# Attention of a two-layer model: the same steps on five engines in another static order

**Profile.** One profiled execution on the slowest core, in us unless ns is written; L12 is line 12 of the kernel. 1 busy time (PEld: TensorE's weight loads), 2 busy tenths in 40 slices (PEclk: granted clock), 3 DMA queues, 4 the chain that ended last, 5 costly groups with the idle time before them and its releaser, 6 DMA issues.

```text
span 893.2 us, 22442 instructions; the slowest of 8 cores (881.6 to 893.2 us)
## 1 busy us (share of the span) xinstructions
PE 780.9 (87%) x8810; PEld 549.9 (62%) x8810; DVE 617.1 (69%) x994; ACT 567.8 (64%) x1265; POOL 519.1 (58%) x978
## 2 busy tenths in 40 slices
PE   6799999999989899774889989899888988889875
PEld 3474333333322788753677777787777877778665
DVE  1668887988750466556678778878678877785435
ACT  1204777788766244344788768788678877776532
POOL 8022443334451033348888888888888888885122
PEclk9988999999975999888899989989899999996999
DMA  7420011110000000031121111112211121101200
GB/s 206 136 83 20 18 30 34 35 36 10 9 3 10 4 1 1 6 110 42 39 55 56 55 61 52 37 36 62 60 61 32 32 62 61 43 3 38 71 1 12
DMA packets 42609, 38.48 MB, mean 43 GB/s; under 512 B 9668, under 2 KB 36804, under 8 KB 42504
## 3 DMA queue, kind: packets, MB, share of 16 engines
q1 hardware_dynamic: 42504, 37.05, 14.7%
HBM read 33.30 MB, written 2.36 MB: 40 GB/s over the span
## 4 chain that ended last, share of the span: by engine, by line
POOL 30%; PE 11%; ACT 8%; issue 5%; DVE 3%; POOLq 0%; DVEq 0%; ACTq 0%
POOL d_term L1501 11%; POOL d_inv L1508 10%; POOL d_rs L1516 4%; POOL d_dec L1459 3%; PE ps L1553 2%; ACT d_acc_kv L1753 2%; PE ps L1672 2%; PE ps L1693 1%; PE ps L1612 1%; ACT d_raw_v L1752 1%; ACT d_ad L1800 1%; PE ps L1685 1%; POOL d_og_l L1476 1%; ACT d_w_sb L1862 1%; DVE d_lane L1951 1%
## 5 line engine op out<-in xcount | busy, mean ns | idle before, releaser
L609 ACT ACTIVATE a_prob<-ps 128x512 f32<-128x512 f32 (+2 forms) x320 | 155.1, 568 | 89.3 <-PE ps L574 87.5
L634 DVE TENSOR_REDUCE a_mx<-ps 128x2 f32<-128x1024 f32 (+3 forms) x160 | 170.4, 1113 | 39.2 <-PE ps L556 32.2
L1553 PE MATMUL ps<-x1p,d_w_parts 128*128 128x512 f32 (+2 forms) x576 | 156.1, 397 | 8.8 <-ACT d_acc_kv L1753 7.1
L511 POOL TENSOR_SCALAR_AFFINE_SELECT a_prob<-a_prob 128x128 f32<-128x128 f32 (+1 forms) x192 | 60.0, 326 | 116.0 <-ACT a_prob L609 112.4
L1501 POOL TENSOR_TENSOR d_term<-d_lane,d_inv 128x24 f32<-128x24 f32 (+5 forms) x224 | 111.1, 496 | 15.3
L1553 PEld LDWEIGHTS ps<-x1p,d_w_parts 128*128 128x128 f32 x576 | 96.4, 200 | 24.1 <-ACT d_acc_kv L1753 9.0
L1508 POOL TENSOR_TENSOR d_inv<-d_inv,d_term 128x24 f32<-128x24 f32 (+5 forms) x224 | 101.0, 451 | 17.6
L588 PE MATMUL ps<-a_prob,a_v 128*32 128x512 f32 (+3 forms) x768 | 93.0, 562 | 0.9 <-ACT a_prob L609 0.9
L574 PE MATMUL ps<-q,k 51*128 51x512 bf16 (+2 forms) x320 | 87.3, 390 | 5.1 <-DMA q<-a_nparts 3.9
L550 PE MATMUL ps<-k,q 48*128 48x512 bf16 (+3 forms) x384 | 68.3, 345 | 7.8 <-DVE a_mx L634 7.1
L1912 DVE SCALAR_TENSOR_TENSOR d_acc_kv<-d_raw_k,d_par,d_acc_kv 128x1023 f32<-128x1023 f32 (+2 forms) x48 | 63.0, 1312 | 12.3 <-ACT d_acc_kv L1753 12.1
(11 more groups left out here) (253 smaller groups left out, 1766.3 us busy)
## 6 DMA issues: line engine op xcount, KB each, us to landing
d_wr<-in_dw SPq DMA_DIRECT2D x16, 512.0 KB, 3.7
d_abc<-scratch_alpha SPq DMA_DIRECT2D x16, 512.0 KB, 4.1
d_gb<-scratch_g SPq DMA_DIRECT2D x16, 128.0 KB, 3.4
d_wo<-in_wo SPq DMA_DIRECT2D x16, 128.0 KB
scratch_q<-p_parts SPq DMA_DIRECT2D x12, 128.0 KB, 2.4
q<-scratch_q SPq DMA_DIRECT2D x16, 96.0 KB
q<-a_nparts SPq DMA_DIRECT2D x96, 2.0 KB
x_tok<-in_x SPq DMA_DIRECT2D x2, 512.0 KB
```

What stands on the lines that cost most here:

```text
L609: inc(nc.scalar.activation(prob[:, y % PB, g:g + heads, off:], ps[:, PLACE["st", n, x], 0:heads * w].rearrange("p (h c) -> p h c", c=w), A ...
L634: inc(nc.vector.tensor_reduce(out, ps[:, bank:bank + 2, 0:heads * w].rearrange("p r (h c) -> p r h c", c=w), AX.X, ALU.max, negate=True), ...
L1553: last = nc.tensor.matmul(out, wp[g][:, k, i, :], xp[:, part, k, tokens], start=(k == 0 and j == 0), stop=(k == KE - 1 and j == 2))
```

**Timings so far.**

- three runs: 895.61, 898.24, 907.23 us
- profiled execution: 894.97 us, span 893.2 us on the slowest core
- busy share of the span: PE 87%, DVE 69%, ACT 64%, POOL 58%
- maxima, L634 DVE: 170.4 us, x160, 39.2 us idle before them
- exponentials, L609 ACT: 155.1 us in the costliest forms, x320, 89.3 us idle before them
- weights, L574 PE: 87.3 us, x320
- 180 to 210 us: PE busy 27.62 of 30.00 us, DVE 24.65, ACT 23.25, POOL 14.68

**Task.**

```python
q, k, v = rope(x @ Wq + bq), rope(x @ Wk + bk), x @ Wv + bv
att = jnp.einsum('bkgid,bkjd->bkgij', q, k) / scale          # 8 kv heads, 4 query heads each
att = jax.nn.softmax(jnp.where(causal, att, -jnp.inf), axis=-1)
y = jnp.einsum('bkgij,bkjd->bkgid', att, v)
x = layernorm(x + y @ Wo + bo)
```

**Modification.** The list of every engine is replaced. No step is added or taken away, and no function is changed; the walk of the lists, the buffers and the waits stay. The loop is also cut at another point, so letters move by one on some engines: what matters is which step stands before which. The lists of PE, DVE and POOL are shown below, and of ACT and SP only what differs.

```diff
     "PE": """
-        E.st.18 D.s1.10 E.st.19 E.st.20 E.pv.3 E.st.21 D.s1.11 E.st.22 E.st.23 D.s1.12 E.st.24 E.st.25 D.s1.13 E.st.26 E.st.27 D.s1.14 E.pv.4 D.s1.15
-        E.st.28 D.s1.16 E.st.29 E.st.30 E.pv.5 D.s1.17 E.st.31 E.st.32 E.st.33 D.s1.18 E.pv.6 D.s1.19 E.st.34 E.st.35 E.st.36 C.s1.0 E.pv.7 E.st.37
-        D.turn.1 E.st.38 E.st.39 E.pv.8 D.st.0 D.st.1 C.s1.1 D.st.2 E.pv.9 C.s1.2 D.st.3 D.st.4 D.st.5 C.s1.3 E.pv.10 D.st.6 C.s1.4 E.pv.11 D.st.7
-        D.st.8 C.s1.5 D.st.9 D.pv.0 D.st.10 C.s1.6 D.st.11 C.s1.7 D.st.12 D.st.13 D.st.14 D.pv.1 D.st.15 C.s1.8 D.st.16 D.pv.2 D.st.17 C.turn.0 C.s1.9""",
+        E.st.7 E.st.8 D.s1.5 E.st.9 E.st.10 D.s1.6 E.pv.0 D.turn.0 E.st.11 E.st.12 E.st.13 D.s1.7 D.s1.8 E.st.14 E.st.15 E.pv.1 E.st.16 E.st.17
+        D.s1.9 E.st.18 E.pv.2 E.st.19 D.s1.10 E.st.20 E.st.21 D.s1.11 E.st.22 E.st.23 E.pv.3 E.st.24 D.s1.12 E.st.25 D.s1.13 E.st.26 E.pv.4 E.st.27
+        E.st.28 D.s1.14 E.st.29 D.s1.15 E.st.30 E.st.31 D.s1.16 E.pv.5 E.st.32 E.st.33 E.st.34 D.s1.17 D.s1.18 E.pv.6 E.st.35 E.st.36 E.st.37
+        D.s1.19 E.pv.7 C.s1.0 E.st.38 E.st.39 C.s1.1 E.pv.8 D.st.0 C.s1.2 D.st.1 D.st.2 E.pv.9 D.turn.1 D.st.3 D.st.4 C.s1.3 D.st.5 C.s1.4 E.pv.10
+        E.pv.11 D.st.6""",
     "ACT": """
...
-        D.st.6 E.o.1 D.st.7 D.st.8 D.st.9 D.st.10""",
+        D.st.6 D.st.7 E.o.1 D.st.8 D.st.9 D.st.10 D.st.11""",
     "DVE": """
-        E.s1.1 E.s1.2 E.s1.3 E.s1.4 E.s1.5 E.s1.6 E.s1.7 E.s1.8 E.turn.0 E.s1.9 E.s1.10 E.s1.11 E.s1.12 E.s1.13 E.s1.14 E.s1.15 E.s1.16 E.s1.17
-        E.s1.18 E.s1.19 E.nm D.s1.0 E.turn.1""",
+        E.s1.9 E.s1.10 E.s1.11 E.s1.12 E.s1.13 E.s1.14 E.s1.15 E.s1.16 E.s1.17 E.s1.18 E.s1.19 E.nm D.s1.0 D.s1.1 D.s1.2 E.turn.1 D.s1.3 D.s1.4
+        D.s1.5 D.s1.6 D.turn.0 D.s1.7 D.s1.8""",
     "POOL": """
-        E.hide.1 E.hide.2 E.hide.3 E.hide.4 E.hide.5 E.hide.6 E.hide.7 E.hide.8 E.hide.9 E.hide.10 E.hide.11 E.hide.28 D.cut.0 E.hide.29 E.hide.30
-        E.hide.31 E.hide.32 D.v E.hide.33 E.hide.34 E.hide.35 E.hide.36 D.cut.1 E.hide.37 E.hide.38 E.hide.39 D.hide.0""",
+        E.hide.2 E.hide.3 E.hide.4 E.hide.5 E.hide.6 E.hide.7 E.hide.8 E.hide.9 E.hide.10 D.cut.0 E.hide.11 E.hide.28 E.hide.29 E.hide.30 E.hide.31
+        E.hide.32 E.hide.33 E.hide.34 D.v E.hide.35 E.hide.36 E.hide.37 E.hide.38 E.hide.39 D.hide.0 D.cut.1 D.hide.1""",
     "SP": """
-        D.rows.0 D.rows.1 E.move C.qk""",
+        B.rows.0 B.rows.1 C.move A.qk""",
```

More of the change, by code:

```diff
@@ L345 @@
+        D.s1.9 E.st.18 E.pv.2 E.st.19 D.s1.10 E.st.20 E.st.21 D.s1.11 E.st.22 E.st.23 E.pv.3 E.st.24 D.s1.12 E.st.25 D.s1.13 E.st.26 E.pv.4 E.st.27
+        E.st.28 D.s1.14 E.st.29 D.s1.15 E.st.30 E.st.31 D.s1.16 E.pv.5 E.st.32 E.st.33 E.st.34 D.s1.17 D.s1.18 E.pv.6 E.st.35 E.st.36 E.st.37
+        D.s1.19 E.pv.7 C.s1.0 E.st.38 E.st.39 C.s1.1 E.pv.8 D.st.0 C.s1.2 D.st.1 D.st.2 E.pv.9 D.turn.1 D.st.3 D.st.4 C.s1.3 D.st.5 C.s1.4 E.pv.10
+        E.pv.11 D.st.6""",
     "ACT": """
-        E.st.11 E.st.12 E.st.13 E.st.14 E.st.15 E.st.16 E.st.17 E.st.18 E.st.19 E.st.20 E.st.21 E.st.22 E.st.23 E.st.24 E.o.0 E.st.25 E.st.26 E.st.27
+        E.st.12 E.st.13 E.st.14 E.st.15 E.st.16 E.st.17 E.st.18 E.st.19 E.st.20 E.st.21 E.st.22 E.st.23 E.o.0 E.st.24 E.st.25 E.st.26 E.st.27
```

**Outcome.** New time over old: 1.0256, so slower.

The new order takes 922.01 us (median of 4 runs) against 898.75 us for the kernel before. The ratio is 1.0256, with a 95% interval from 1.0219 to 1.0293: clearly slower, and outside the predicted range. One of the four runs, 938.13 us, fell into a slower state of the chip, and the ratio goes by the fast runs alone. The profiled execution took 919.09 us, with a span of 917.4 us on its slowest core. The functions stand one line lower than before (L634 is now L635, L574 now L575).

The account below looks back on a forecast made before the run. The prediction took the vector engine as fullest, though not full, in attention's 26.05 us units. Per unit, 3.4 us new idle against 2.1 saved, less 0.8, gave 8 x 0.5 = 4 us more: 902 us, range 884 to 914.

Parts of the forecast that it names:

- VectorE is the fullest engine: Attention: its 20 maxima and three small steps take about 22 us of a 26.05 us unit; fullest, but not full.
- Moving the first cut ahead of mask 28 removes VectorE's hole at weights 0: Weights 0: first rows start up to 3.66 us earlier, the stall vanishes, saving 2.1 us x 8 units = 17 us.
- The late turn brings a new stall at weights 12: Weights 12: rows land 9.4 us after weights 0, wanted at 7.2; stall 2.2 us, vector engine idle about 3.4 us.
- The 8.3 us in that sum: Vector engine at weights 12: 8.3 us less 4.9 us of maxima and a copy gives about 3.4 us idle.
- A unit then takes about half a microsecond more: Attention unit: 3.4 us new idle against 2.1 saved, 0.8 taken back; 8 x 0.5 = 4 us more.
- 0.8 for shorter waits: Attention unit: 0.8 us taken back from the 1.3 us more, for shorter waits elsewhere.
- The strongest way to the other side: Second rows land in time or the stall is absorbed; the 17 us stay saved, about 881 us.

**Why the prediction was wrong.**

The main cause of the measured slowdown is the second turn, which the new order puts behind weights 2 and two further maxima. Its maxima then reach the operand of weights 12 by cut and DMA too late, by 2.36 to 2.74 us in six of the eight units and by 1.3 and 1.9 us in the first and last, and TensorE's clock falls to half with that hole. By the length of a unit the late rows cost 2.22 us and the half clock 2.97 us. With only this turn put back early the new order took 884.6 us; as it stands, 922.0 us. The loss of 37.4 us less the 14 us that the rest of the new order gives is the measured 23 us.

- **VectorE is the fullest engine: not by the trace.** From 180 to 210 us of the kernel before, TensorE's matmuls fill 27.62 of 30 us by the records and VectorE's work 24.65. A slower TensorE had nothing to hide in, and the prediction gave it no term.
- **Moving the first cut ahead of mask 28 removes VectorE's hole at weights 0: right in direction, wrong in size.** The prediction counted all of the 2.10 us that VectorE idles there, up to 17 us. Put alone into the old kernel, this move brought 898.3 to 886.5 us, but the hole only shrank to 1.65 us and a unit from 26.02 to 25.17 us. The row wait was 1.29 us on the weight loads but only 0.38 us on the matmuls, and part of the 12 us came from rarer half-clock stretches, for which the prediction had no term.
- **The late turn brings a new stall at weights 12: right.** From turn copy to release 7.4 us were forecast and 7.38 measured; a hole of 2.2 us was forecast, and TensorE's matmuls waited 2.36 us. VectorE was to idle 3.4 us there and did for 3.31 us. (The 8.3 us in that sum, from the copy to the next score tile, stand in it without their working; the trace has 205.84 - 197.37 = 8.47 us.)
- **A unit then takes about half a microsecond more: wrong, and the step that failed.** The sum put the steps behind the hole at their lengths in a stretch of the old trace at full clock, and had no term for the clock. In the new kernel the granted clock went from 1.00 to 0.50 at the hole, and at 204.76 us, for one, it stayed there through the next nine microseconds and more; its matmuls filled that stretch and yet fed VectorE too slowly. A unit took 29.67 us, against 26.02 before and about 26.5 forecast. With dummy matmuls in the hole, and the rows just as late, the clock stayed at 1.00, a unit took 26.70 us and the kernel 906.1 us, within the range and 4 us from the forecast. The missing term was thus the clock, 2.97 us a unit and 12 to 18 us of the kernel.
- **That the rest of the sum then nearly fits is in part luck.** It took 2.1 us off a unit for the first hole and 0.8 for shorter waits, and added 3.4 for the new one: 0.5 us more. Measured, the new order with its second turn early takes 26.02 - 24.48 = 1.54 us off a unit, and the late rows at full clock add 2.22 us: 0.68 us more. The gain was forecast 1.4 us too large and the cost 1.2 us, and the two errors nearly cancel.
- **The strongest way to the other side, the stall absorbed and 881 us: not what happened,** but it is close to what the new order gives with the turn early, 884.6 us.

The Trainium skill, "TensorE: Matmul & The Clock Gate", section "HAM oscillation — how this bites in real kernels", describes this pattern: TensorE waits for a DMA, the clock drops to half, and the work behind the wait starts slow each time. The trace agrees from the second unit on, with 1.00 before each hole and 0.50 behind it (the first hole, at 85 us, lay inside a stretch at 0.50). The same page's "Loop structure matters more than you think" says that copies by VectorE don't break the full clock, but long DMA waits between matmuls do. The traces agree in part. The ordinary short waits on VectorE left the clock at 1.00 with the second turn early (30 us windows from 120 to 240 us), and in the new order a DMA wait of 2.36 us did not leave it there. But in the kernel before it also fell at about 221 us, where the matmuls waited 0.19 to 0.49 us at a time for maxima and no DMA was waited for; by this case a thin stretch without a DMA wait can be enough.

What stays open is how the loss splits between the clock and the late rows. The medians of the runs give the clock 15.9 us, but they come from different sets of runs; the ratios to the kernel before give 1.3%, or 12 us. In the profiled runs the attention part, from the start of the first maximum to that of the last exponential and averaged over the eight cores, takes 264.2 us in the new order, 246.7 with the dummies and 228.3 with the second turn early: 17.5 us for the clock and 18.4 for the late rows. Neither can be called the larger. It also stays open why some holes were followed by a shorter stretch at half clock than others.

**What to carry to other kernels.**

Where TensorE is as busy as here (27.6 of 30 us by the records) in a stage that another engine seems to bound, price a new hole in it twice: its length, and the stretch at half clock behind it (here 2.2 and 3.0 us a unit). Before a hole is counted as a gain, ask what holds the engine once the named wait is gone: here 1.65 of 2.10 us stayed. When a step that starts a chain of copy, cut and DMA is moved later in a static order, add up that chain (here 7.4 us) against the first reader, even if every engine looks better filled; and move the two ends of such chains one at a time, as here one move gained 12 us and the other lost 37.

**What the runs showed of the hardware.**

- A hole of 2.36 us on TensorE came with a fall of the granted clock from 1.00 to 0.50 (1.2 GHz), and it stayed at 0.50 through three whole windows of 3 us that its matmuls filled by the records. Waits on rows of 0.38 to 0.89 us on the matmuls in the kernel before, between 102 and 233 us, were followed by no fall for 14 us or more.
- The clock also fell without a DMA wait: in the kernel before, TensorE was busy 0.73, 0.64 and 0.80 us of three successive microseconds, and in the third the clock fell to half for 3.4 us.
- Filling the hole with 2.27 us of matmuls on data that nobody reads was enough to keep 1.00 in all of 120 to 270 us on the slowest core, and gave back 12 to 18 us of the kernel.
- One call of a 128x128 float32 matmul shows as two matmuls of about 0.12 us, so 18 calls took 4.29 us where 0.12 us for each call had been reckoned.
- Six row transfers of 2 KB took 3.97 us to issue, and weights 12 was released 1.08 us behind the last: in this chain of 7.38 us the issue is the longest part.
